# Cross-attention on eight cores: the second and later input loads issued after two warm-up matmuls

### Which function is being tuned?

```python
Q = jnp.einsum('bqd,de->bqe', x, Wq) + bq          # x, ctx: (16, 256, 512), all float32
K = jnp.einsum('bkd,de->bke', ctx, Wk) + bk        # Wq, Wk, Wv: (512, 512)
V = jnp.einsum('bkd,de->bke', ctx, Wv) + bv
attn = softmax(jnp.einsum('bqe,bke->bqk', Q, K), axis=-1)
out = jnp.einsum('bqk,bke->bqe', attn, V) + x
```

### What was edited?

SP issues the first chunk of x and Wq as before, then waits for a semaphore that PE raises when its second pseudo-random warm-up matmul is done. All other loads come behind that wait, in the same order. Nothing else is changed.

```diff
+HELD_FOR = 2
...
-        bits_done, noise_done = sem("bits_done"), sem("noise_done")
+        bits_done, noise_done, warmup_begun = sem("bits_done"), sem("noise_done"), sem("warmup_begun")
...
             for c in range(DC):
+                if c == 1:
+                    sp.wait_ge(warmup_begun, 1)
                 sp.dma_start(xq_raw[:, c, :], xT_Wq[c]).then_inc(xq_loaded[c], 16)
...
             pe.wait_ge(noise_done, 1)
-            for _ in range(NOISY_WARMUPS):
-                nc.tensor.matmul(bank[7][:, 0:L], noise[:, 0, 0:P], noise[:, 1, :], start=True, stop=True)
+            for n in range(NOISY_WARMUPS):
+                mm = nc.tensor.matmul(bank[7][:, 0:L], noise[:, 0, 0:P], noise[:, 1, :], start=True, stop=True)
+                if n == HELD_FOR - 1:
+                    mm.then_inc(warmup_begun, 1)
```

### Where does the old version spend its time?

How to read it: one execution, slowest core, us unless ns; L and a number is a source line. 1 busy time by engine, 2 the same in 40 slices (tenths; PEclk the granted TensorE clock), 3 DMA queues, 4 the chain that set the end, 5 groups by cost and what they waited for, 6 DMA issues and landing times.

```text
span 54.3 us, 667 instructions; the slowest of 8 cores (54.0 to 54.5 us)
## 1 busy us (share of the span) xinstructions
PE 50.4 (93%) x252; PEld 42.9 (79%) x252; DVE 28.4 (52%) x42; ACT 22.0 (40%) x37; POOL 8.7 (16%) x12
## 2 busy tenths in 40 slices
PE   4999799999999999999999999999999999999900
PEld 3799588888888888888888899998788888888700
DVE  0300878189787899997555052333045090565820
ACT  4400641775767999615553134444070421300000
POOL 4000000000000004970099970000000000000000
PEclk9999999999999999999999999999999999999999
DMA  0499898999999997895000000000000000005582
GB/s 0 100 311 199 244 290 294 325 320 256 380 413 413 247 136 83 204 392 220 15 0 0 0 0 0 0 0 0 0 0 0 0 0 0 0 0 193 193 308 78
DMA packets 2721, 7.62 MB, mean 140 GB/s; under 512 B 416, under 2 KB 672, under 8 KB 2720
## 3 DMA queue, kind: packets, MB, share of 16 engines
q1 hardware_dynamic: 2720, 7.61, 47.1%
HBM read 6.56 MB, written 1.05 MB: 140 GB/s over the span
## 4 chain that ended last, share of the span: by engine, by line
PE 84%; DMA 9%; ACT 1%; DVE 1%; issue 0%
PE bank L284 22%; PE bank L282 22%; PE bank L283 22%; DMA xq_raw<-in_xT_Wq_dram 9%; PE bank L307 6%; PE bank L313 5%; PE bank L310 5%; PE bank L365 2%; ACT xq_hi L162 1%; DVE out_rows L275 1%
## 5 line engine op out<-in xcount | busy, mean ns | idle before, releaser
L212 DVE TENSOR_TENSOR v_lo<-bank,v_hi 128x512 fp32r<-128x512 f32 x4 | 2.8, 692 | 8.6 <-ACT v_hi L162 8.6
L282 PE MATMUL bank<-wv_hi,ck_hi 128*128 128x512 f32 x16 | 6.5, 404 | 0.0
L162 ACT CAST xq_hi<-xq_raw 128x384 fp32r<-128x384 f32 (+2 forms) x6 | 3.7, 656 | 6.5 <-DMA xq_raw<-in_xT_Wq_dram 6.5
L283 PE MATMUL bank<-wv_lo,ck_hi 128*128 128x512 f32 x16 | 6.3, 392 | 0.0
L284 PE MATMUL bank<-wv_hi,ck_lo 128*128 128x512 f32 x16 | 6.2, 390 | 0.0
L212 DVE TENSOR_TENSOR xq_lo<-xq_raw,xq_hi 128x640 fp32r<-128x640 f32 (+1 forms) x8 | 5.2, 688 | 2.0 <-ACT xq_hi L162 2.0
L282 PE MATMUL bank<-ck_hi 128*128 128x512 f32 x16 | 6.2, 389 | 0.0
L283 PE MATMUL bank<-ck_lo,ck_hi 128*128 128x512 f32 x16 | 6.2, 389 | 0.0
L284 PE MATMUL bank<-ck_hi,ck_lo 128*128 128x512 f32 x16 | 6.2, 389 | 0.0
L152 POOL TENSOR_TENSOR wv_lo<-wv_raw,wv_hi 128x512 fp32r<-128x512 f32 x2 | 3.0, 1520 | 19.7 <-ACT wv_hi L162 19.7
L162 ACT CAST v_hi<-bank 128x512 fp32r<-128x512 f32 x4 | 2.3, 586 | 8.0 <-PE bank L284 8.0
(11 more groups left out here) (51 smaller groups left out, 91.8 us busy)
## 6 DMA issues: line engine op xcount, KB each, us to landing
xq_raw<-in_xT_Wq_dram SPq DMA_DIRECT2D x4, 512.0 KB, 7.1
ck_raw<-in_cT_Wk_dram SPq DMA_DIRECT2D x4, 512.0 KB, 10.2
wv_raw<-in_Wv_dram SPq DMA_DIRECT2D x2, 512.0 KB, 12.8
x_rows<-in_x_dram SPq DMA_DIRECT2D x1, 1024.0 KB, 18.4
out_dram<-out_rows SPq DMA_DIRECT2D x3, 256.0 KB, 2.5
bv_rows<-in_bv_dram SPq DMA_DIRECT2D x1, 256.0 KB, 15.2
out_dram<-out_rows SPq DMA_DIRECT2D x2, 128.0 KB, 2.1
bqk_col<-in_bqk_dram SPq DMA_DIRECT2D x1, 4.0 KB, 8.6
```

The lines of the kernel that those rows point to most:

```text
L162: nc.scalar.copy(hi, raw).then_inc(done, 1)
L212: nc.vector.tensor_tensor(lo, raw, hi.bitcast(F32), ALU.subtract).then_inc(done, 1)
L282: nc.tensor.matmul(dst, a_hi, b_hi, start=first, stop=False)
L283: nc.tensor.matmul(dst, a_hi, b_lo, start=False, stop=False)
```

### What were the times without the change?

| | us |
|---|---|
| time, median of 3 (lowest, highest) | 56.59 (56.42, 62.14) |
| the profiled execution's own time | 56.79 |
| its spans, cores 0 to 7 | 54.3, 54.0, 54.5, 54.2, 54.1, 54.1, 54.2, 54.3 |
| PE busy, core 0 | 50.4 of 54.3 (93%) |
| granted TensorE clock, cores 0 to 7 | 1.0, 0.991, 1.0, 0.995, 1.0, 0.997, 1.0, 1.0 |
| core 2, moved in 2.00:2.70, 2.70:3.40, 3.40:4.00, 4.00:4.70, 4.70:5.40 us | 146, 316, 314, 252, 263 GB/s |
| core 2, fourth chunk of x and Wq: lo split ends, its first matmul starts | 13.38, 14.63 |
| core 1: last matmul ends, span ends | 50.51, 54.0 |
| core 2: last matmul ends, span ends | 51.55, 54.5 |

### What did the forecast say?

PE, busy from first Q matmul to last, was the bound. Starting 0.4 us earlier plus a first pass up to 0.5 shorter gave say 0.5 on late cores; with about half losable at the end, 56.59 - 0.3 = 56.3 us, range 55.8 to 56.9.

### What happened to the run time?

New time over old: 1.0091, so slower.

| | before | changed |
|---|---|---|
| time, median of 8 (lowest, highest), us | 56.48 (56.40, 62.39) | 57.31 (56.74, 62.93) |
| ratio, 95% interval | 1 | 1.0091 [1.0058, 1.0125] |
| spans of the profiled execution, cores 0 to 7 | 54.3, 54.0, 54.5, 54.2, 54.1, 54.1, 54.2, 54.3 | 54.0, 54.4, 54.8, 54.5, 53.0, 54.5, 54.0, 54.4 |
| its own time, us | 56.79 | 56.87 |

The change made the kernel slower by 0.9%, about 0.5 us; 0.3 us faster had been forecast. The medians are of all executions; the ratios leave out those in which some cores ran longer at a lower clock and those over 1.5% above the fastest of their kernel (here 2 of 8 before and 3 of 8 after), so a ratio can differ from that of the medians.

The account below looks back on a forecast made before the run.

Parts of the forecast that it names:

- The first chunk lands sooner when it travels alone: Load of the first chunk: without chunks 1 to 3 sharing traffic, it lands on all cores at about 4.4 us.
- The second chunk is issued 1.25 us later: SP's issue behind the wait: second warm-up ends near 2.6 us, so the second chunk goes out some 1.25 us later.
- Its data start 1.3 us after that, at 3.9, so the loads lose 0 to 0.3 us: DMA stream: second chunk's data start near 3.9 us, when the first is nearly through; DMA loses 0 to 0.3 us.
- The slack of 0.9 us in front of the second chunk: Second chunk, ready about 8.3 us, wanted at 9.19: 0.9 us of slack holds 0.5 earlier demand and 0.3 delay.
- The first pass gets up to 0.5 us shorter: PE's first pass over the first chunk: up to 0.5 us shorter, besides a start 0.4 us earlier.
- The cores were taken alike: First chunk on all cores at about 4.4 us; gain 0.5 us on cores that land late, nothing on the others.
- Half of a gain can be lost behind the last matmul: End of kernel: core 1's last matmul came 1.04 us before core 2's, its span only 0.5 us shorter.
- The strongest way to a slower time: Hole over 1 us in DMA; PE meets second, then fourth chunk late; all cores lose about 0.6 us: 57.2 us.

### Why was the prediction wrong?

The prediction was 56.3 us, 0.3 us faster; the change came out slower, by a ratio of 1.0091 [1.0058, 1.0125], 0.5 us of 56.48, and by 1.0111 [1.0073, 1.0149] when measured again.

**The main cause** is a hole in the stream of loads behind the first chunk of x and Wq, in front of the second, which PE needs next. The second chunk is issued at 2.79 us instead of 1.17 (a chunk of x and Wq is 512 KB; ScalarE starts to split it when it has landed, and PE makes three passes over it). On core 2 the rate, 252 and 263 GB/s before the change from 4.0 to 5.4 us, falls to 64 and 41 GB/s; the second chunk is split at 8.86 us instead of 7.75, and PE, which had no wait there, idles 0.54 us. On all eight cores the end of the work moved by what PE's start on the second chunk moved, within 0.21 us. With the same wait put one chunk later, so that two chunks are in flight over it, the time was that of the kernel before (ratio 1.0006 [0.9973, 1.0040]), though everything from the third chunk on was still held. With the wait in its place but released at once, also (0.9985 [0.9944, 1.0026]). So it is the late issue of the second chunk, not the wait, the semaphore or the later start of the other loads. A hold to 4.50 us made it worse (1.0218 [1.0141, 1.0296]).

Point by point:

- *The first chunk lands sooner when it travels alone.* Right on the mean of the cores, 4.40 us for 4.92, but not on all cores as forecast (4.4 on each). The four that were late before were split at 3.90 to 4.75 instead of 5.36 to 5.51, but three of the other four got it later than before, at 4.84 to 4.91 instead of 4.23 to 4.42. On core 2 PE began right behind its warm-ups, at 5.55 instead of 5.93.
- *The second chunk is issued 1.25 us later.* Mis-sized: 1.62 us (1.17 to 2.79). The forecast's own 2.6 us for the end of the second warm-up gives 1.4.
- *Its data start 1.3 us after that, at 3.9, so the loads lose 0 to 0.3 us.* This is the step that failed. The 1.3 us, for which the rows named with it show no data, are about the first sign of data (before the change 0 GB/s until 1.8 us and 102 to 2.0, after an issue at 0.74), not the time at which a useful rate is reached. Core 3 was back above 300 GB/s only from 4.7 us, 1.9 us after the issue, and core 2 above 200 only from 5.4, 2.6 us after it. Until 6.0 us core 2 had moved 258 KB less than before the change, 0.8 us at 320 GB/s; core 3, 12 KB less.
- *The slack of 0.9 us in front of the second chunk holds 0.5 us of earlier demand and 0.3 us of delay.* The form of the sum was right and so was its first term: on core 2 the third pass over the first chunk started 0.48 us earlier (8.27 to 7.79). The second term was 1.11 us (7.75 to 8.86) instead of 0.3. PE can start 0.56 us after the split does, so the slack was 9.19 - 7.75 - 0.56 = 0.88 us; 0.48 + 1.11 - 0.88 = 0.71 us were lost, which turned 0.48 us of gain into 0.23 of loss (9.19 to 9.42). The trace calls 0.54 us of that idle, since it lets the last matmul before the wait end later.
- *The first pass gets up to 0.5 us shorter.* It did not: on core 2 it took 1.48 us for 1.58, and 0.38 of the 0.48 us came from the earlier start. On core 3 it took 1.67 for 1.24.
- *The cores were taken alike.* They are not: in each pair of neighbours one got the second chunk at 6.45 to 7.19 us, the other at 8.48 to 8.86. On one core alone, the neighbour idle, the changed kernel had a hole too (109 and 181 GB/s from 3.4 to 4.7 us), but the second chunk came at 7.19 us, and PE lost at most 0.22 us to it. So the later landing on one core of each pair goes with the neighbour's traffic; this rests on one execution, and whether the hole costs a lone core anything was not measured against the kernel before. The time is that of the slowest core: over the executions compared, the fastest core's span hardly moved (53.45 to 53.33 us), the slowest core's rose from 54.35 to 55.02.
- *Half of a gain can be lost behind the last matmul.* It did not matter: core 2's last output operation started 0.38 us later (51.59 to 51.97), of which 0.23 us were there at the first pass over the second chunk (9.19 to 9.42); the passes over that chunk, each right behind its split now, gave 0.13 more (the second pass 1.04 us after the first for 0.91).
- *The strongest way to a slower time* was named much as it came: a hole of over 1 us and PE into a late second chunk, for 57.2 us. The range up to 56.9 left it out, with the hole sized at 0.3 us or less. Not all cores lost, as it had it, and on core 2 PE waited for the second chunk only, not for the fourth.

The Trainium skill, "HBM Reference", section "Specifications (TRN2)", says that the two cores of a domain share its bandwidth, about 358 GB/s each when both stream, and about 425 for one that streams alone. The traces agree in kind: 414 GB/s from 7 to 8 us on the core that ran alone, 307 and 328 on cores 2 and 3 from 6 to 8 us with all eight running. In the hole, from 4.7 to 5.4 us, core 2 moved 41 and core 3 334 GB/s. Together that is 375, far less than the 635 that the two moved from 6 to 8 us, so the memory's full rate was not what held core 2 back there; what did is open. What picks the late core is open too: before the change cores 0, 2, 4 and 6 were late with the first chunk, with it cores 1, 2, 5 and 7.

Also open is how the loss would go if both cores of a pair were held by different amounts; that was not tried.

### What carries over to other kernels?

Before a load is held back to let another through, ask what will be in flight meanwhile: the hold must be covered by bytes already issued, counted to the moment at which a useful rate is back (1.9 to 2.6 us after the issue here), not to the first byte. Holding from the second transfer on lost 0.9%, from the third on nothing that could be measured (0.9973 to 1.0040). Where neighbours share a memory, take the slack that a load has on the worst core of a pair, since the slowest core sets the time; and look whether the engine that gains can use an earlier landing at all (here its warm-ups let core 2 start only 0.4 us earlier).

### What did the hardware show that was not expected?

- From an issue into a drained queue to a useful rate: with the other loads held until the tenth pseudo-random warm-up, and so issued at 4.50 us, core 5 moved nothing until 5.2, 61 GB/s to 5.6, 154 to 6.0 and 246 to 6.4. The Trainium skill, "DMA: Bandwidth & Descriptors", section "Latency and other measured facts", gives about 0.6 us to the first byte for this path; here core 5 had no bytes for 0.7 us (two cores had some by then, and one had none until 1.1 us), and over 200 GB/s took it 1.5 us.
- A later issue is partly repaid: from issue to split the second chunk took 6.0 us (issued at 1.17), 5.0 (2.79), 4.2 (3.65) and 4.1 us (4.50), mean of eight cores, the third of them on a chip whose mean clock was 0.95. Of 1.71 us more hold, 0.6 to 0.8 us reached the time.
- In the kernel before and the changed one, one core of each pair gets the first chunk later than the other, by 0.75 to 1.28 us; the unheld stream kept that difference at the second chunk (7.51 to 7.79 against 6.48 to 6.64), the hole widened it to 1.3 to 2.4 us.
